# Scores computed transposed on column halves of TensorE's array, and values multiplied per sequence on row halves

**Profile.** How to read it: one execution, slowest core, us unless ns; L and a number is a source line. 1 busy time by engine, 2 the same in 40 slices (tenths; PEclk the granted TensorE clock), 3 DMA queues, 4 the chain that set the end, 5 groups by cost and what they waited for, 6 DMA issues and landing times.

```text
span 1352.0 us, 17393 instructions
## 1 busy us (share of the span) xinstructions
PE 1243.2 (92%) x6136; PEld 1034.2 (76%) x6136; DVE 809.3 (60%) x1883; ACT 439.9 (33%) x692; POOL 406.5 (30%) x251
## 2 busy tenths in 40 slices
PE   5899999999999999999989999999999999996504
PEld 4788888888888888877778888888888888885201
DVE  7433333333333333385877676767676777777998
ACT  3353323343434343432332323222223222136304
POOL 6230303030303030240462525252534344220002
PEclk9899999999999999999989999999999999998857
DMA  6220201010201011020210110102020200000001
GB/s 225 78 71 8 71 8 70 8 70 8 70 8 58 20 33 37 7 58 1 78 70 8 39 40 16 61 0 78 0 78 0 78 0 33 0 2 1 0 0 63
DMA packets 45267, 52.55 MB, mean 39 GB/s; under 512 B 7216, under 2 KB 24752, under 8 KB 45232
## 3 DMA queue, kind: packets, MB, share of 16 engines
q1 hardware_dynamic: 44656, 51.81, 11.5%
q10 hardware_dynamic: 576, 0.28, 0.1%
HBM read 49.98 MB, written 2.10 MB: 39 GB/s over the span
## 4 chain that ended last, share of the span: by engine, by line
PE 83%; DVE 12%; ACT 1%; issue 1%; DMA 1%; POOL 1%; DVEq 0%; SPq 0%; ACTq 0%
PE ring L373 22%; PE ring L375 21%; PE ring L374 21%; PE scores L455 8%; DVE rot L1349 2%; PE ring L519 2%; PE ring L521 2%; PE ring L520 2%; DVE rot L1345 2%; PE scores L490 2%; DVE rot L1347 2%; PE ring L495 1%; DMA wq_raw<-in_wq 1%; PE scores L389 1%; POOL wo_lo L897 1%
## 5 line engine op out<-in xcount | busy, mean ns | idle before, releaser
L1120 DVE TENSOR_TENSOR probs_t_lo<-scores,probs_t_hi 64x512 fp32r<-64x512 f32 x128 | 88.2, 689 | 252.5 <-ACT probs_t_hi L717 226.9
L373 PE MATMUL ring<-wo_hi,o_hi 128*128 128x512 f32 x512 | 203.0, 396 | 0.5 <-POOL wo_lo L897 0.5
L373 PE MATMUL ring<-z_hi,wq_hi 128*128 128x512 f32 x512 | 200.6, 392 | 1.7 <-DVE z_lo L1058 1.7
L375 PE MATMUL ring<-wo_hi,o_lo 128*128 128x512 f32 x512 | 199.8, 390 | 0.0
L375 PE MATMUL ring<-z_hi,wq_lo 128*128 128x512 f32 x512 | 199.7, 390 | 0.0
L374 PE MATMUL ring<-z_lo,wq_hi 128*128 128x512 f32 x512 | 199.7, 390 | 0.0
L374 PE MATMUL ring<-wo_lo,o_hi 128*128 128x512 f32 x512 | 199.3, 389 | 0.0
L1079 DVE TENSOR_TENSOR x<-ring,x 128x512 f32<-128x512 f32 x128 | 88.1, 689 | 116.7 <-PE ring L375 116.7
L739 ACT ACTIVATE o_hi<-ring 128x512 fp32r<-128x512 f32 x128 | 76.0, 597 | 239.9 <-PE ring L521 236.3
L935 POOL TENSOR_TENSOR probs<-probs,row_inv_sb 128x512 f32<-128x512 f32 x64 | 65.5, 1044 | 278.8 <-DVE row_inv_sb L1109 278.7
L717 ACT ACTIVATE probs_t_hi<-scores 64x1024 fp32r<-64x1024 f32 x64 | 65.3, 1020 | 204.2 <-PE scores L490 203.4
(11 more groups left out here) (247 smaller groups left out, 2108.0 us busy)
## 6 DMA issues: line engine op xcount, KB each, us to landing
wq_raw<-in_wq SPq DMA_DIRECT2D x16, 1024.0 KB, 7.2
wo_raw<-in_wo SPq DMA_DIRECT2D x16, 1024.0 KB, 5.3
x<-in_x SPq DMA_DIRECT2D x2, 1024.0 KB, 9.8
wk_raw<-in_wkv SPq DMA_DIRECT2D x8, 256.0 KB, 7.8
wv_raw<-in_wkv SPq DMA_DIRECT2D x8, 256.0 KB, 2.7
wk_raw<-in_wk SPq DMA_DIRECT2D x8, 256.0 KB, 7.3
wv_raw<-in_wv SPq DMA_DIRECT2D x8, 256.0 KB, 2.7
out_x<-x SPq DMA_DIRECT2D x8, 256.0 KB, 2.2
```

Source lines behind the costliest of these rows:

```text
L373: pe.matmul(dst, hi_a[c], hi_b[c], start=(c == 0), stop=False)
L375: last = pe.matmul(dst, lo_a[c], hi_b[c], start=False, stop=stop and c == n - 1)
L1120: dve.tensor_tensor(probs_t_lo[rows, :, second, :].rearrange("p b (a n) -> p b a n", a=2), scores[rows, :, two * 2 * P:(two + 1) * 2 * P]. ...
```

**Starting point.**

| | before |
|---|---|
| median of 3 runs | 1353.42 us (1350.27 to 1353.54) |
| the profiled execution: time, span | 1353.53 us, 1352.0 us |
| TensorE matmul busy | 1243.2 us (92%), 6136 instructions |
| VectorE busy | 809.3 us (60%) |
| ScalarE busy | 439.9 us (33%) |
| GpSimd busy | 406.5 us (30%) |
| granted TensorE clock, mean | 0.966 |

**Computes.**

```python
scores = einsum('blkgd,bmkd->bkglm', q, k) * scale      # per sequence: 64 x 64 per head
# layer 1 alone: rotary embedding of q and k, and scores = where(mask == 0, -1e9, scores)
attn = softmax(scores, axis=-1)
o = einsum('bkglm,bmkd->blkgd', attn, v).reshape(B, L, 4096)
x = x + o @ Wo
```

**Patch.** Scores are now made transposed: for each sequence the 64 keys are stationary and the 256 query columns (4 heads x 64) stream past, and the two sequences of a pair write to partitions 0 to 63 and 64 to 127, which are the two column halves of the array. ScalarE copies the result to SBUF, and TensorE turns it with eight 128 x 128 transposes behind the value projection, so that the softmax finds heads and queries on the partitions as before. After the softmax, a pair's transposed probabilities hold both sequences on 64 partitions each without zeros, and each sequence's product with its values uses 64 rows of the array (partitions 0 to 63 or 64 to 127) and 256 columns, each half into a bank of its own. The clearing of the zero blocks goes away.

```diff
-        probs_t_hi = sb("probs_t_hi", [P, PAIRS, 2, GH * S], F32R)
-        probs_t_lo = sb("probs_t_lo", [P, 2, 2, GH * S], F32R)
+        probs_t_hi = sb("probs_t_hi", [P, PAIRS, GH * S], F32R)
+        probs_t_lo = sb("probs_t_lo", [P, PAIRS, GH * S], F32R)
...
+                    for d in range(2):
+                        for b in (2 * d, 2 * d + 1):
+                            for odd in range(2):
+                                seq = 2 * b + odd
+                                mm = pe.matmul(scores[S * odd:S * odd + S, d, (b % 2) * GH * S:(b % 2 + 1) * GH * S],
+                                               k[:, seq * S:seq * S + S], q_by_seq[:, seq].rearrange("p h s -> p (h s)"),
+                                               start=True, stop=True)
+                        mm.then_inc(a["scores_t_ready"], 1)
+
+                def turn_scores():
+
+                    pe.wait_ge(a["scores_t_out"], s * 2 + 2)
                     for hp in range(2):
-                        for b in range(HB):
-                            width = 2 * S if b < HB - 1 else S
-                            mm = pe.matmul(scores[:, hp, b * S:b * S + width],
-                                           q_by_seq[:, b, 2 * hp:2 * hp + 2, :].rearrange("p h s -> p (h s)"),
-                                           k[:, b * S:b * S + width], start=True, stop=True)
+                        for b in range(PAIRS):
+                            mm = pe.transpose(scores[:, hp, tok(b)], scores_t[:, b, hp * P:(hp + 1) * P], ident[:])
                         mm.then_inc(a["scores_ready"], 1)
...
-                for b in range(PAIRS):
-                    if b % 2 == 0:
-                        pe.wait_ge(a["pt_split"], s * 4 + b + 2)
-                    if b >= 2 and not first:
-                        pe.wait_ge(a["o_added"], s * 4 - 4 + b - 1)
-                    dst = bank(h, 11 + b)
-                    pe.matmul(dst, v_hi[:, b, :], probs_t_hi[:, b, :, :], start=True, stop=False)
-                    pe.matmul(dst, v_hi[:, b, :], probs_t_lo[:, b % 2, :, :], start=False, stop=False)
-                    pe.matmul(dst, v_lo[:, b, :], probs_t_hi[:, b, :, :], start=False, stop=True).then_inc(a["pv_ready"], 1)
+                pe.wait_ge(a["pt_split"], s * 2 + 2)
+                for d in range(2):
+                    if d and not first:
+                        pe.wait_ge(a["o_added"], s * 4 - 4 + 2)
+                    for b in (2 * d, 2 * d + 1):
+                        cols = slice((b % 2) * GH * S, (b % 2 + 1) * GH * S)
+                        for v, probs_t, start, stop in ((v_hi, probs_t_hi, True, False), (v_hi, probs_t_lo, False, False),
+                                                        (v_lo, probs_t_hi, False, True)):
+                            for odd in range(2):
+                                rows = slice(S * odd, S * odd + S)
+                                mm = pe.matmul(bank(h, 11 + 2 * d + odd)[:, cols], v[rows, b, :], probs_t[rows, b, :],
+                                               start=start, stop=stop)
+                                if stop and b % 2:
+                                    mm.then_inc(a["pv_ready"], 1)
...
+                for d in range(2):
+                    act.wait_ge(a["scores_t_ready"], s * 2 + d + 1)
+                    act.activation(scores_t[:, 2 * d:2 * d + 2, :].rearrange("p b n -> p (b n)"), scores[:, d, :], ACT.Copy)\
+                        .then_inc(a["scores_t_out"], 1)
...
-                for second in range(2):
-                    rows = slice(S * second, S * second + S)
-                    act.activation(probs_t_hi[rows, :, second, :].rearrange("p b (a n) -> p b a n", a=2),
-                                   scores[rows, :, :].rearrange("p a (b n) -> p b a n", b=PAIRS),
+                for hp in range(2):
+                    act.activation(turned_heads(probs_t_hi, hp), scores[:, hp, :].rearrange("p (b n) -> p b n", n=P),
                                    ACT.Copy).then_inc(a["pt_hi_ready"], 1)
...
+                def probs_t_low(hp):
+
+                    dve.wait_ge(a["pt_hi_ready"], s * 2 + hp + 1)
+                    dve.tensor_tensor(turned_heads(probs_t_lo, hp), scores[:, hp, :].rearrange("p (b n) -> p b n", n=P),
+                                      turned_heads(probs_t_hi, hp), ALU.subtract).then_inc(a["pt_split"], 1)
```

**Effect.** Faster: a run takes 2.9% less time than it did.

The changed kernel takes 1312.46 us (median of 4 runs, 1312.17 to 1313.08) against 1352.71 us before in the same comparison (4 runs, 1350.27 to 1353.54): ratio 0.9706, 95% interval 0.9689 to 0.9723, 40 us less. The profiled execution's span is 1310.8 us, against 1352.0.

A forecast was written before the change was run, and what follows sets the result against it. TensorE was taken to bound the kernel. Per half-group -1.85 - 1.36 + 1.03 = -2.18 us, times 32 = -70 us, gave 1283.7 us; about two thirds of this gain gave 1309 us, range 1280 to 1375.

The forecast's parts named there:

- two half-array products run at once: In scores and products with values: all of the gain comes from this concurrency, since as many columns stream as before.
- The strongest slower case: Half-array products do not overlap, only the extra transposes remain: 32 times 1.03 = +33 us, 1386 us; slower overall had chance 0.20.
- TensorE bounds these stages: Where the change acts, TensorE is 92% of the span, so what leaves it leaves the time, 32 times.
- The scores: Scores stage of each half-group, 3.71 us before: full overlap of half-array products gives -1.85 us.
- The products with values: Two blocks per half-group, twice 1.36 us before: full overlap of half-array products gives -1.36 us.
- full-overlap sum: Per half-group, -1.85 - 1.36 + 1.03 = -2.18 us; times 32, -70 us, giving 1283.7 us.
- weight loads, switches and the first half-groups: Reasons to take only about two thirds of the gain: doubled value loads, array-shape switches, each layer's first exposed copy.
- six changes of shape: Six switches of array shape per half-group, each of which may cost something; no separate size given.
- The eight extra transposes: Turning the scores in each half-group should cost what the eight transposes of the probabilities cost, +1.03 us.
- The first half-group of each layer: Its very first half-group shows the copy between the products and the turning, a loss without its own size.
- The later softmax: Begins some 3.5 us later, against five projections of 2.7 us each: no new wait, or a few tenths.
- point forecast: Whole kernel: 1309 us, from about two thirds of the full gain; faster had chance 0.72.

**Why the prediction was right on the time, and where its terms were off.**

- Main cause. The change was expected to pay because two half-array products run at once, and it does: of the 40 us gained, 32 are 26 steady half-groups (all but the first two intervals of each layer) at 1.24 us each. Made alike but with every half-array product on the same half, the kernel took 1409.5 us instead of 1312.5, two products with values took 0.235 us instead of 0.117, and the 16 records of a scores stage 3.67 us instead of 1.95. Without the overlap the change would have lost 56 us against the 1353.2 us before: eight more transposes in each of 32 half-groups are 28 us of it (0.88 us each time), and the changes of shape at the ends of the two blocks of values some 21 us, an estimate from the 0.39 and 0.28 us that they add to a block with both halves at work. The strongest slower case had been put at 1386 us, for the transposes alone, which left the switches out.
- TensorE bounds these stages, so what leaves it leaves the time: right. A half-group went from 34.90 to 33.67 us with no new wait in the steady ones, TensorE's busy time fell by 42.0 us and the span by 41.2. (The prediction's 35.1 us for a half-group took a window's edge, 1009.49, for the start of the scores, which is 1009.72.)
- The scores, put at -1.85 us per half-group, gave -1.60 (3.48 to 1.88 us). With this part alone the kernel took 1333.2 us.
- The products with values, put at -1.36 us for full overlap, gave -0.63. This is the term that was mis-sized. Inside a block the overlap is nearly whole, pairs start 0.117 us apart. At both ends of a block the change between full array and row halves costs: 0.09 us of gap and 0.10 more before the second pair on entry, 0.09 and 0.11 on the way back. The two blocks are short, 0.70 us of streaming each. One more exit and entry per half-group, with the same products and no new wait, cost 0.46 us, 13.4 us in all. With this part alone the kernel took 1334.0 us.
- The prediction had set a third of the full-overlap sum aside for weight loads, switches and the first half-groups: -2.18 became about -1.4 per half-group. The steady ones gave -1.24, so 43% was lost and not a third. The third was a guess that no row supported. The doubled weight loads cost next to nothing, 0.117 us per pair of 256 columns where half of a full-array product of 512 takes 0.113; the switches took most of it. The prediction counted six changes of shape in a half-group; there are five, as the second block of values is followed directly by the scores.
- The eight extra transposes, put at +1.03 us, cost +0.88. The 1.03 was the union of their records, which runs over into the next product; the distance to the next start was the right measure. The same holds for scores before: 3.71 by the window of loads, 3.48 by starts.
- The first half-group of each layer was expected to lose by the copy between products and turning. The copies did show, 1.7 us of waits in all. But layer 1's first half-group became 5.0 us shorter, 28.64 to 23.65 us from scores to scores, and this was not foreseen. Before, TensorE stopped between the first and the second half of its products with values for low parts that VectorE had not yet made, 1.50 us, and that at a clock already down. The stop, and the window of the whole stretch (bounds, length, TensorE's busy time with count, granted clock, DMA share, GB/s), before:

```profile
692.50 0.79 PE L519 MATMUL ring<-probs_t_hi,v_hi 128*128 128x512 f32 x1 [1.50 <-DVE probs_t_lo L1120]
...
688.50:695.20 6.70, 5.14 (x12) 0.54 0.00 0
```

and the window after:

```profile
670.70:672.70 2.00, 1.95 (x24) 0.78 0.04 8
```

  The same work took 6.7 us at a mean granted clock of 0.54, near the lower of its two levels (1.2 and 2.4 GHz), and now takes 2.0 us at 0.78. All low parts are ready at the block's start, so the 1.50 us stop is gone, and the fall to the lower level comes about 1.1 us after the block's first product instead of 0.5, past the middle of a block that is now short. The clock stood at the lower level from 689.1 to 695.9 before, and from 671.8 to 675.3 now. Most of the slow time hits the scores behind it: that stage took 3.09 us (672.75 to 675.84) against 1.88 elsewhere. Over this half-group and the next about 2.8 us net stay as a gain beyond the steady 1.24 each. The kernel with the values part alone has the short first half-group too (23.61 us). The one with the scores part alone takes 26.6 us, and it separates the two causes, because it keeps the stop while its granted clock stays at 1.00 throughout:

```profile
682.40 0.50 PE L533 MATMUL ring<-probs_t_hi,v_hi 128*128 128x512 f32 x1 [1.50 <-DVE probs_t_lo L1145]
```

  Its stretch from the first product with values to the scores takes 4.70 us (679.28 to 683.98) against 6.67 before (688.56 to 695.23), with the same products and the same stop, so the low clock was worth about 2.0 us before. Each of these is one profiled execution. Why the clock fell in some and not in this one stays open, and so does how much of the 5.0 us every run of the change gets.
- The later softmax (VectorE's first work on the scores 5.40 us behind their start instead of 1.94) fitted behind the five projections, as predicted. One wait did grow that had not been foreseen: in the last half-group of each layer TensorE waits 1.5 us instead of 0.2 for GpSimd to make the low part of the output weights, 2.6 us in all.

In sum, from the first scores stage to the last lay 1136.4 us before (47.8 to 1184.2) and 1097.1 after (48.2 to 1145.3), 39.3 less: 26 steady intervals at -1.24 us are 32 us, and the starts of the two layers with what lies between them 7 us. The other 2 us of span fall behind the last scores stage. The time came out 3.5 us above the point forecast, 1309 us, as two misses met: less from the products, more from the start of layer 1. The mechanism was the predicted one, but that the point came so close is partly luck.

The Trainium skill, "TensorEngine Tiling (Array Packing)", Key Properties, says that a change of tiling mode drains TensorE. The traces agree in that each change of shape shows a gap: 0.31 to 0.32 us between starts at each entry from the full array where 0.227 is usual. "TensorE: Matmul & The Clock Gate" of the Trainium skill, Part 3, says that matmuls on different row or column groups run concurrently. For row groups 0.117 us instead of 0.235 for two products bears it out, and for column groups 1.95 us instead of 3.67 for a scores stage points the same way.

**What to carry to other kernels.**

Products that use half of the array's rows or columns can be worth splitting off where the two halves run side by side, and the gain is read from the distance between starts, not from the length of records. One more stay in the half-array shape cost 0.46 us here to enter and leave, so put such products in few long blocks, and let row-half and column-half blocks follow each other directly. Leaving out multiplied zeros is no gain by itself: here as many columns stream as before, and only the overlap shortened their time (without it the kernel took 1409.5 us instead of 1312.5).

**What the runs showed that was not expected.**

- TensorE did not need neighbours in the queue to be on different halves. With six products of one half ahead of six of the other, the first product of the second half started when three had started; with two plain fp32 products in a row (four records) the scores stage grew by only 0.05 us, 1.95 to 2.00. That order cost 19 us; putting all products on one half cost 97.
- A change of shape shows in two places: a gap of 0.09 us, and a longer distance to the second product (0.22 instead of 0.117 us on row halves, 0.34 instead of 0.227 on the full array).
- Behind the return to the full array the products are also a little further apart for a while, the next seven 0.234 us in the mean instead of 0.227. This is not a mark of the change of shape alone: in the kernel before, behind a scores stage on the whole array, the second product also comes after 0.32 us (1013.20 to 1013.52) and the next seven are 0.231 us apart. What the two have in common was not tried.
